# A recurrent scan with two steps per loop pass, a copied drive tile and moved sums of squares

## The chip, the cores and the metric

One core of one Trainium2 chip runs the whole program. The metric is the device time of one execution in microseconds (us); the kernel before and the changed kernel are run on the same kind of chip, and the median of several executions counts.

## The reference, cut to what matters

The input `x` (32 sequences of 32 steps, 256 wide) drives a recurrence of two coupled states q and p, both 32 x 256, integrated by one Runge-Kutta step of fourth order per time step. What the scan gives is then the input of an attention block and of a mixture of eight experts; the result is added to `x`. Only the recurrence is touched by the change:

```
def _derivative(q, p, drive, coupling, bias):
    i_couple = jnp.tanh(q) @ coupling.T
    dq = q - q ** 3 / 3.0 - p + drive + i_couple + bias
    dp = EPSILON * (q + ALPHA - BETA * p)
    return (dq, dp)

def _rk4_step(q, p, drive, coupling, bias):
    dq1, dp1 = _derivative(q, p, drive, coupling, bias)
    dq2, dp2 = _derivative(q + 0.5 * DT * dq1, p + 0.5 * DT * dp1, ...)
    dq3, dp3 = _derivative(q + 0.5 * DT * dq2, p + 0.5 * DT * dp2, ...)
    dq4, dp4 = _derivative(q + DT * dq3, p + DT * dp3, ...)
    q_next = clip(q + DT / 6.0 * (dq1 + 2 * dq2 + 2 * dq3 + dq4))
    p_next = clip(p + DT / 6.0 * (dp1 + 2 * dp2 + 2 * dp3 + dp4))
```

Each step needs the one before it, so the 32 steps run one after the other, and in each the four stages do.

## The kernel before, in words

The program is written engine by engine; semaphores with absolute counts order the engines. Ahead of the scan, SyncE (SP in the profile) loads the inputs of the scan, then the attention weights. GpSimd (POOL, lines 454 to 464) scales the first half of the drive and adds the bias, VectorE (DVE, line 717) the second half. Then comes the scan, after it the norm (from line 567 on ScalarE, 777 on VectorE, 1116 on TensorE), attention, routing and the experts.

The state lies turned: 128 partitions hold 32 columns of each quarter of the width, so one state is a tile of 128 x 64 (`W` is 64). In the scan, TensorE sums everything that is linear into PSUM, one bank per stage (`SUM_BANK`) and one for the rest of the p update (`REST_BANK`). There are three kinds of matmul on TensorE:

- `add` (line 1052, the matmul at 1055) adds a tile times a number: the matrix is a scaled unit matrix, cut into four pieces of 32 columns, so an `add` is four matmuls. In the trace each of these matmuls stands as two records, so an `add` is eight.
- `couple(k)` (line 1059, the matmul at 1067) adds tanh(q) times the coupling: sixteen matmuls, 32 records.
- `close(k)` (line 1071) waits for the cubic term `kap` of VectorE, adds it, and signals ScalarE and VectorE that stage k is done.

At the head of a step one matmul with a whole 128 x 128 unit matrix (line 1075, two records) puts the drive of step t, read straight out of the drive array at a computed address, into bank 0 and starts that bank. Then come `couple(0)`, which waits for ScalarE's tanh of the new state, the `add` of r ("minus", which waits for VectorE's r), the `add` of the scaled state ("lin1"), and `close(0)`. Behind it stand `square_sums` (line 1034, the matmul at 1038: two matmuls of one column, four records, that sum the squares of the state for a later norm; they wait for every ScalarE instruction of the step before), four `add`s, `couple(1)`, `close(1)`, and so on to `close(3)` and the `add` of q4, the last of the step, which lets VectorE compute r.

ScalarE (ACT, from line 532) does for each stage a tanh and a square out of PSUM and in two of them a copy of a piece of the weights (line 542, work for a later stage of the kernel that is spread over the steps). After the fourth stage it does tanh and square of the new state, waits for VectorE's `qscaled`, copies the state into the array `trace` (line 556) and squares it once more into `sq_norm` (line 558). All of these but the weight copies have line 538, that of the helper.

VectorE (from line 719) does in a step `kap1` (line 753: min of the square with a constant, times the state), `w` (drive minus r), three `lead` tiles (737), then for each stage the cubic term (744), the state (740) and a piece of the weights (749); at the end r (771, waits for the `add` of q4) and `qscaled` (773, waits for the square of ScalarE).

Every engine works strictly in the order written. TensorE, VectorE and ScalarE each have a loop in hardware with one step per pass (`STEPS = 1`; ScalarE has two loops, of 4 and 28 steps), so each engine branches back once a step.

Of the kernel before, what the change touches and what calls it, by code (L numbers as in the profile page):

```python
# [17 lines left out]
STEPS = 1  # L18
# [38 lines left out]
def combine():  # L57
# [20 lines left out]
    "lin1": LAST + LAST / STAGE[0],  # L78
# [75 lines left out]
def build(nc, drive_in, x_tok, cond, coupling_t, coefs, bias, ln_w, ff_ln_w, wqkv, wo, gate_w, w1, w3, w2, table, out):  # L154
    ctx = ExitStack()
    with ctx:
# [36 lines left out]
        drive = sb("drive", [P, T, W])  # L193
# [57 lines left out]
        def rk():  # L251
            return rk_room.take(W)
# [5 lines left out]
        w_sb, r_sb = rk(), rk()  # L258
# [110 lines left out]
        DVE0, ACT0 = 2, 4  # L369
# [9 lines left out]
        DVE_AT = numbered("kap1 w lead2 lead3 lead4 kap2 q2 kap3 q3 kap4 q4 r qscaled")  # L379
        ACT_AT = numbered("tanh2 sq2 tanh3 sq3 tanh4 sq4 tanh1 sq1 trace norm")  # L380
# [73 lines left out]
        def _(pool):  # L454
# [4 lines left out]
            pool.wait_ge(in_rk, 16 * N_RK_IN)  # L459
            nc.gpsimd.tensor_scalar(bias_now, bias_sb, BETA, -ALPHA, ALU.mult, ALU.add).then_inc(bias_ok, 1)  # L460
# [58 lines left out]
        def _(act):  # L519
# [11 lines left out]
            nc.scalar.activation(sq_norm, q_start, ACT.Square).then_inc(rk_act, 1)  # L531
            def steps(r):
                for t in (r * STEPS + k for k in range(STEPS)):
                    def dve_at(name):
                        act.wait_ge(rk_dve, t * RK_DVE + DVE0 + DVE_AT[name])

                    def do(out, src, func, **kw):
                        nc.scalar.activation(out, src, func, **kw).then_inc(rk_act, 1)  # L538

                    def high(i):  # L540
                        src, hl, n = PIECES[i]
                        nc.scalar.activation(hl[:, 0, ds(t * n, n)], src[:, ds(t * n, n)], ACT.Copy).then_inc(wh_ok, 1)

                    for k in range(1, 4):
                        act.wait_ge(rk_mm, t * 4 + k)
                        made = bank[SUM_BANK[k - 1]][:, 0:W]
                        do(tanh_sb, made, ACT.Tanh, scale=STAGE[k - 1])
                        do(sq_sb, made, ACT.Square, scale=STAGE[k - 1])
                        if k <= len(PIECES):
                            high(k - 1)  # L550
                    act.wait_ge(rk_mm, t * 4 + 4)
                    made = bank[SUM_BANK[3]][:, 0:W]
                    do(tanh_sb, made, ACT.Tanh, scale=LAST)
                    do(sq_sb, made, ACT.Square, scale=LAST)
                    dve_at("qscaled")
                    do(trace[:, :, :].rearrange("p c (b t) -> p c b t", t=T)[:, :, :, ds(t, 1)],
                       q_scaled.rearrange("p (c b o) -> p c b o", c=DC, o=1), ACT.Copy, scale=LAST)
                    do(sq_norm, q_scaled, ACT.Square, scale=LAST)

# [144 lines left out]
        def _(dve):  # L704
# [9 lines left out]
            ts(q_scaled, q_start, 1.0 / LAST, None, ALU.mult).then_inc(rk_dve, 1)  # L714
            dve.wait_ge(bias_ok, 1)
            driven = drive[:, 0:T, :].rearrange("p t (c b) -> p c t b", c=DC)
            ts(driven[:, 1], driven[:, 1], BETA, bias_now[:, 1:2], ALU.mult, ALU.add).then_inc(drive_ok, 1)
            dve.wait_ge(drive_ok, 2)
            with dve.Fori(0, T // STEPS) as r:
                for t in (r * STEPS + k for k in range(STEPS)):  # L720
# [30 lines left out]
                    act_was("sq1")  # L751
                    dve.wait_ge(rk_dve, t * RK_DVE + DVE0)
                    do("kap1", stt(kap, sq_sb, CLAMP * CLAMP, q_scaled, ALU.min, ALU.mult))
# [19 lines left out]
                    do("qscaled", ts(q_scaled, bank[SUM_BANK[3]][:, 0:W], CLAMP / LAST, -CLAMP / LAST, ALU.min, ALU.max))  # L773
                    assert done == list(DVE_AT)

# [254 lines left out]
        def _(pe):  # L1030
# [11 lines left out]
            pe.wait_ge(drive_ok, 2)  # L1042
            pe.wait_ge(scale_ok, len(COEFFICIENTS))
            with pe.Fori(0, T // STEPS) as r:
                for t in (r * STEPS + k for k in range(STEPS)):
# [13 lines left out]
                    def couple(k):  # L1059
                        if k == 0:  # L1060
                            pe.wait_ge(rk_act, t * RK_ACT + ACT0 + ACT_AT["tanh1"] - RK_ACT)
                        else:
                            act_at(f"tanh{k + 1}")
                        for c, to in itertools.product(range(DC), range(DC)):
                            for j in range(QN):
                                at_col = j * W + to * B
                                mm(bank[SUM_BANK[k]][j * B:(j + 1) * B, to * B:(to + 1) * B],  # L1067
                                   coupling_sb[:, c, at_col:at_col + B], tanh_sb[:, c * B:(c + 1) * B],
                                   start=False, stop=False, skip_group_check=True)

                    def close(k):
# [3 lines left out]
                    mm(bank[SUM_BANK[0]][:, 0:W], scale_of["w"], drive[:, ds(t, 1), :].rearrange("p a b -> p (a b)"),  # L1075
                       start=True, stop=False, skip_group_check=True)
# [3 lines left out]
                    pe.wait_ge(rk_dve, t * RK_DVE + DVE0)  # L1080
                    add(SUM_BANK[0], "lin1", q_scaled)
                    close(0)

                    pe.wait_ge(rk_act, t * RK_ACT + ACT0)
                    square_sums(t)
                    add(REST_BANK, "r_in_r", r_sb, start=True)
                    add(REST_BANK, "q1_in_r", q_scaled)
                    dve_at("lead2")
                    add(SUM_BANK[1], "w", lead2, start=True)
                    add(SUM_BANK[1], "r_in_2", r_sb)  # L1090
# [21 lines left out]

                    dve_at("q4")
# [291 lines left out]
```

## Time and profile before

| what | value |
|---|---|
| median of 3 runs | 657.32 us (655.42 to 660.61) |
| the profiled execution, its own time | 656.97 us |
| its span, first to last instruction | 654.9 us |
| around the span | 2.1 us |
| mean granted TensorE clock | 0.923 |
| the scan, from the first matmul to the table load behind it | 11.07 to 169.51 us |

The rows further down are of the profiled execution. PE is the matmul part of TensorE, PEld its weight loads, DVE VectorE, ACT ScalarE, POOL GpSimd; a q behind the name means the sequencer of that engine. An entry of the timeline merges like instructions that follow each other: it gives the start, the time to the end of the last of them, and their number behind the x; what stands in brackets is the idle time of the engine ahead of it, and which instruction ended it. In the chain "issue" is time in which the engine waited for nothing that the profile shows.

### The profile page before, as it was taken

To read this page: it belongs to the slowest core of one execution; us is meant where nothing else is said; L and a number is where in the kernel's file an instruction comes from. 1 tells how busy PE (TensorE), PEld (TensorE's weight loads), DVE (VectorE), ACT (ScalarE), POOL (GpSimd) and SP (SyncE) were. 2 spreads that over 40 slices of the span, in tenths; PEclk is the share of its full clock that TensorE was granted. 3 is DMA by queue.
4 is the path that set the end of the run, shared out by engine and by line. 5 is a ranking of instruction groups with operands and counts; after the bars stand their busy time and mean duration, and the time that the engine had idled before them with its cause. 6 is when DMAs were issued, how large, how long until landed. Compare 5 with 4: busy or idle time off the path is not lost.

```text
span 654.9 us, 30459 instructions
## 1 busy us (share of the span) xinstructions
PE 560.5 (86%) x12643; PEld 455.4 (70%) x12644; DVE 300.6 (46%) x850; ACT 217.1 (33%) x675; POOL 121.7 (19%) x97
## 2 busy tenths in 40 slices
PE   2899999999696698979877833999999999999992
PEld 2788888888586687879777822466666666666662
DVE  2466666666487838758653265112222222122220
ACT  3344444444453544634632220112212112122120
POOL 1000000000053432514400002022322313213211
PEclk9799999999797898989996665899999999999997
DMA  8300000000400000000040062225655612112113
GB/s 302 139 1 0 0 0 0 0 0 0 170 0 3 1 1 2 2 3 0 1 168 1 1 236 93 73 59 157 200 184 172 220 24 32 18 30 32 16 24 81
DMA packets 21304, 40.03 MB, mean 61 GB/s; under 512 B 1936, under 2 KB 15504, under 8 KB 20880
## 3 DMA queue, kind: packets, MB, share of 16 engines
q1 hardware_dynamic: 16816, 33.53, 14.5%
q0 software_dynamic: 4464, 6.16, 5.6%
q8 instruction: 18, 0.29, 0.2%
q14 instruction: 6, 0.05, 0.0%
HBM read 34.44 MB, written 6.29 MB: 62 GB/s over the span
## 4 chain that ended last, share of the span: by engine, by line
PE 72%; issue 10%; DVE 8%; POOL 3%; ACT 3%; DMA 2%; POOLq 0%; SPq 0%; DVEq 0%; ACTq 0%
PE bank L1311 22%; PE bank L1055 13%; PE bank L1331 10%; PE bank L1067 7%; PE bank L1210 6%; PE bank L1320 3%; POOL work L475 3%; PE bank L1075 2%; DVE split_inputs L852 2%; PE bank L1133 2%; DVE work L818 1%; PE bank L1172 1%; DVE work L813 1%; PE bank L1195 1%; ACT split_inputs L606 1%
## 5 line engine op out<-in xcount | busy, mean ns | idle before, releaser
L1311 PE MATMUL bank<-work 128*128 x368 | 149.0, 549 | 2.0 <-ACT work L680 1.2
L1055 PE MATMUL bank<-work 128*32 128x64 f32 x5120 | 109.8, 227 | 3.2 <-issue 3.2
L1311 PEld LDWEIGHTS bank<-work 128*128 128x128 f32 x368 | 68.9, 194 | 57.7 <-issue 56.3
L475 POOL TENSOR_TENSOR work<-work 128x512 f32<-128x512 f32 x40 | 53.1, 1332 | 259.9 <-DVE work L818 259.9
L1055 PEld LDWEIGHTS bank<-work 128*32 128x32 f32 x5120 | 85.1, 112 | 4.0 <-issue 3.3
L1331 PE MATMUL bank<-work 128*128 x322 | 73.4, 380 | 0.5 <-ACT work L690 0.5
L1133 PE MATMUL bank<-split_inputs,split_weights 128*128 128x256 f32 x480 | 65.6, 299 | 4.4 <-DVE split_inputs L808 3.5
L538 ACT ACTIVATE work<-bank 128x64 f32<-128x64 f32 x256 | 43.3, 221 | 77.7 <-PE bank L1055 77.7
L1133 PEld LDWEIGHTS bank<-split_inputs,split_weights 128*128 128x128 f32 x480 | 63.4, 207 | 5.6 <-issue 4.4
L514 POOL DMA_INDIRECT sum<-work,target_i x23 | 36.4, 1584 | 163.8 <-DVE work L1015 160.8
L1331 PEld LDWEIGHTS bank<-work 128*128 128x128 f32 x322 | 59.4, 190 | 7.9 <-issue 0.8
L1067 PE MATMUL bank<-work 128*32 128x32 f32 x4096 | 62.4, 200 | 0.0
L586 ACT ACTIVATE work<-bank 64x512 f32<-64x512 f32 x80 | 47.4, 592 | 41.0 <-DVE work L813 39.5
L690 ACT ACTIVATE work<-bank 128x512 f32<-128x512 f32 x23 | 13.7, 597 | 134.7 <-PE bank L1320 134.7
L1067 PEld LDWEIGHTS bank<-work 128*32 128x32 f32 x4096 | 51.0, 112 | 3.8
L1004 DVE TENSOR_TENSOR work<-work,bank 128x448 f32<-128x448 f32 x46 | 28.6, 621 | 53.0 <-PE bank L1311 44.6
L1210 PE MATMUL bank<-split_weights,split_inputs 128*128 128x256 f32 x384 | 50.4, 293 | 0.0
L1210 PEld LDWEIGHTS bank<-split_weights,split_inputs 128*128 128x128 f32 x384 | 49.1, 201 | 0.0
L818 DVE TENSOR_TENSOR work<-work,const 128x512 f32<-128x512 f32 x40 | 41.6, 1044 | 10.6 <-ACT work L586 10.6
L1010 DVE COPY work<-bank 128x384 f32<-128x384 f32 x23 | 12.8, 557 | 72.6 <-PE bank L1320 72.6
L492 POOL DMA_INDIRECT work<-normed_rows,token_i x24 | 26.8, 1116 | 77.7 <-DVE target_i L993 59.6
L1015 DVE TENSOR_SCALAR work<-bank,slot_gate 128x256 f32<-128x256 f32 x23 | 11.1, 484 | 63.1 <-PE bank L1331 63.1
(142 smaller groups left out, 581.6 us busy)
## 6 DMA issues: line engine op xcount, KB each, us to landing
work<-w SPq DMA_DIRECT2D x24, 896.0 KB, 6.6
work<-wqkv SPq DMA_DIRECT2D x1, 2688.0 KB, 13.5
work<-wo SPq DMA_DIRECT2D x1, 1792.0 KB, 17.7
drive<-drive_in SPq DMA_DIRECT2D x1, 1024.0 KB, 6.1
normed_rows<-trace SPq DMA_DIRECT2D x1, 1024.0 KB, 11.3
trace<-x_tok SPq DMA_DIRECT2D x1, 1024.0 KB, 5.2
sum<-drive SPq DMA_DIRECT2D x1, 1024.0 KB, 4.7
work<-wqkv SPq DMA_DIRECT2D x1, 384.0 KB, 6.7
```

Of the source, the lines that this page charges most:

```text
L475: tt(rotated(hp), by_head(rope_a[:, hp % ROPE_BUFFERS, :]), by_head(swapped[:, hp % ROPE_BUFFERS, :]), ALU.add).then_inc(rot_ok, 1)
L514: nc.gpsimd.indirect_dma_start(out=sum_dram, out_offset=bass.IndirectOffsetOnAxis(ap=target_i[:, s:s + 1], axis=0), in_=y_sb[:, s % 2, :], ...
L538: nc.scalar.activation(out, src, func, **kw).then_inc(rk_act, 1)
L586: nc.scalar.activation(swapped[64 * half:64 * half + 64, hp % ROPE_BUFFERS, :], src, ACT.Copy).then_inc(swap_ok, 1)
L818: tt(by_t(half), by_t(half), sin_b, ALU.mult).then_inc(b_ok, 1)
L1004: tt(hidden[:, h * FH:(h + 1) * FH], silu[:, h * FH:(h + 1) * FH], bank[2 * h + 1][:, 0:FH], ALU.mult).then_inc(hidden_ok, 1)
L1055: last = mm(bank[to][own, 0:W], scale_of[scale][:, own], x, start=start, stop=stop, skip_group_check=True)
L1067: mm(bank[SUM_BANK[k]][j * B:(j + 1) * B, to * B:(to + 1) * B], coupling_sb[:, c, at_col:at_col + B], tanh_sb[:, c * B:(c + 1) * B], start ...
L1133: last = mm(out, stat_of(a), move_of(b), start=(at == 0), stop=(at == n - 1))
L1210: last = mm(bank[3][:, 0:D], o_hl[:, a, h, :], wo_hl[:, b, h, :], start=False, stop=(h == H - 1 and a == 1), skip_group_check=True)
L1311: last = mm(bank[2 * h + m][:, 0:FH], rows_t[:, c, :], weights(turn, (m * DC + c) * FF + h * FH, FH), start=(c == 0), stop=(c == DC - 1))
L1331: last = mm(bank[7][:, 0:D], hidden_t[:, f, :], weights(turn, 2 * DC * FF + f * D, D), start=(f == 0), stop=(f == FC - 1))
```

## The change

- TensorE, VectorE and ScalarE take two steps per loop pass.
- The matmul of line 1075 is gone. ScalarE, as the last of its instructions in a step, copies the next step's drive into a small tile `drive_now`; TensorE adds it with an `add` of four matmuls behind `couple(0)` and behind the `add` of r. That `add` waits until ScalarE has done everything of the step before, the new copy included. The drive array gets one more step of zeros (a memset by GpSimd) for the copy of the last step, and one copy stands ahead of the loop.
- The `add` "lin1" is gone: its term goes into the cubic. VectorE computes `limited` (the limited square plus a constant) as the last instruction of a step, and `kap1` is then the product of two tiles, which waits for `limited` instead of for ScalarE's square.
- `square_sums` moves from behind `close(0)` to behind `close(3)`, ahead of the `add` of q4.
- Behind `close(0)`, the `add` of r into bank 1 changes places with that of `lead2`.

```diff
--- before.py
+++ after.py
@@ -15,7 +15,8 @@
 ds = bass.ds
 
 P = 128
-STEPS = 1
+STEPS = 2
+PE_STEPS = 2
 FIRST = 4
 B, T, D = 32, 32, 256
 DC = D // P
@@ -75,7 +76,6 @@
 COEFFICIENTS = {
     "w": 1.0 / BETA,
     "minus": -1.0 / BETA,
-    "lin1": LAST + LAST / STAGE[0],
     "kap1": -LAST / 3.0,
     "kap2": -STAGE[0] / 3.0,
     "kap3": -STAGE[1] / 3.0,
@@ -190,7 +190,7 @@
         raw, room = work[:, 0:RAW], work[:, RAW:RAW + ROOM]
         const = sb("const", [P, C_END])
         trace = sb("trace", [P, DC, TOK])
-        drive = sb("drive", [P, T, W])
+        drive = sb("drive", [P, T + 1, W])
         ln_sb = sb("ln_sb", [P, DC])
         ffw_row = sb("ffw_row", [P, D])
         gate_sb = sb("gate_sb", [P, DC, E])
@@ -255,7 +255,7 @@
         q2, q3, q4 = rk(), rk(), rk()
         sq_sb, sq_norm, kap = rk(), rk(), rk()
         lead2, lead3, lead4 = rk(), rk(), rk()
-        w_sb, r_sb = rk(), rk()
+        w_sb, r_sb, limited, drive_now = rk(), rk(), rk(), rk()
         unit_sb = rk_room.take(P + 1)
         scale_of = {n: rk_room.take(P) for n in COEFFICIENTS}
         bias_sb = rk_room.take(DC)
@@ -366,7 +366,7 @@
         block = ctx.enter_context(nc.Block())
 
         N_RK_IN = 4
-        DVE0, ACT0 = 2, 4
+        DVE0, ACT0 = 3, 5
         SUM_BANK, REST_BANK = (0, 1, 3, 4), 5
         N_ATTN = 2
 
@@ -376,8 +376,8 @@
 
         SCALED_BY_DVE = list(COEFFICIENTS.items())[::2]
         SCALED_BY_ACT = list(COEFFICIENTS.items())[1::2]
-        DVE_AT = numbered("kap1 w lead2 lead3 lead4 kap2 q2 kap3 q3 kap4 q4 r qscaled")
-        ACT_AT = numbered("tanh2 sq2 tanh3 sq3 tanh4 sq4 tanh1 sq1 trace norm")
+        DVE_AT = numbered("kap1 w lead2 lead3 lead4 kap2 q2 kap3 q3 kap4 q4 r qscaled limited")
+        ACT_AT = numbered("tanh2 sq2 tanh3 sq3 tanh4 sq4 tanh1 sq1 trace norm drive")
         RK_DVE, RK_ACT = len(DVE_AT), len(ACT_AT)
         NORM_BANK = (0, 1, 3, 7)
         LOGIT_BANK = (2, 4)
@@ -457,6 +457,7 @@
             for s in (xcur_ok, rot_ok, y_free, y_free):
                 pool.sem_inc(s, 1)
             pool.wait_ge(in_rk, 16 * N_RK_IN)
+            nc.gpsimd.memset(drive[:, T, :], 0.0).then_inc(drive_ok, 1)
             nc.gpsimd.tensor_scalar(bias_now, bias_sb, BETA, -ALPHA, ALU.mult, ALU.add).then_inc(bias_ok, 1)
             pool.wait_ge(bias_ok, 1)
             driven = drive[:, 0:T, :].rearrange("p t (c b) -> p c t b", c=DC)
@@ -529,6 +530,8 @@
             act.wait_ge(rk_act, 2)
             act.sem_inc(rk_act, 1)
             nc.scalar.activation(sq_norm, q_start, ACT.Square).then_inc(rk_act, 1)
+            act.wait_ge(drive_ok, 3)
+            nc.scalar.activation(drive_now, drive[:, 0, :], ACT.Copy).then_inc(rk_act, 1)
             def steps(r):
                 for t in (r * STEPS + k for k in range(STEPS)):
                     def dve_at(name):
@@ -556,6 +559,7 @@
                     do(trace[:, :, :].rearrange("p c (b t) -> p c b t", t=T)[:, :, :, ds(t, 1)],
                        q_scaled.rearrange("p (c b o) -> p c b o", c=DC, o=1), ACT.Copy, scale=LAST)
                     do(sq_norm, q_scaled, ACT.Square, scale=LAST)
+                    do(drive_now, drive[:, ds(t + 1, 1), :].rearrange("p a b -> p (a b)"), ACT.Copy)
 
             act.wait_ge(in_first, 16 * N_ATTN)
             with act.Fori(0, FIRST // STEPS) as r:
@@ -712,10 +716,12 @@
 
             ts(r_sb, q_start, BETA, -ALPHA, ALU.mult, ALU.add).then_inc(rk_dve, 1)
             ts(q_scaled, q_start, 1.0 / LAST, None, ALU.mult).then_inc(rk_dve, 1)
+            dve.wait_ge(rk_act, 2)
+            ts(limited, sq_sb, CLAMP * CLAMP, -3.0 - 3.0 / STAGE[0], ALU.min, ALU.add).then_inc(rk_dve, 1)
             dve.wait_ge(bias_ok, 1)
             driven = drive[:, 0:T, :].rearrange("p t (c b) -> p c t b", c=DC)
             ts(driven[:, 1], driven[:, 1], BETA, bias_now[:, 1:2], ALU.mult, ALU.add).then_inc(drive_ok, 1)
-            dve.wait_ge(drive_ok, 2)
+            dve.wait_ge(drive_ok, 3)
             with dve.Fori(0, T // STEPS) as r:
                 for t in (r * STEPS + k for k in range(STEPS)):
                     done = []
@@ -748,9 +754,8 @@
                         dve.wait_ge(wh_ok, t * len(PIECES) + i + 1)
                         tt(hl[:, 1, ds(t * n, n)], src[:, ds(t * n, n)], as_f32(hl[:, 0, ds(t * n, n)]), ALU.subtract).then_inc(wl_ok, 1)
 
-                    act_was("sq1")
                     dve.wait_ge(rk_dve, t * RK_DVE + DVE0)
-                    do("kap1", stt(kap, sq_sb, CLAMP * CLAMP, q_scaled, ALU.min, ALU.mult))
+                    do("kap1", tt(kap, limited, q_scaled, ALU.mult))
                     do("w", tt(w_sb, drive[:, ds(t, 1), :].rearrange("p a b -> p (a b)"), r_sb, ALU.subtract))
                     own("w")
                     lead(1, lead2)
@@ -771,6 +776,7 @@
                     do("r", ts(r_sb, bank[REST_BANK][:, 0:W], CLAMP * BETA - ALPHA, -CLAMP * BETA - ALPHA, ALU.min, ALU.max))
                     act_at("sq1")
                     do("qscaled", ts(q_scaled, bank[SUM_BANK[3]][:, 0:W], CLAMP / LAST, -CLAMP / LAST, ALU.min, ALU.max))
+                    do("limited", ts(limited, sq_sb, CLAMP * CLAMP, -3.0 - 3.0 / STAGE[0], ALU.min, ALU.add))
                     assert done == list(DVE_AT)
 
 
@@ -1039,10 +1045,10 @@
                 return last
 
             pe.wait_ge(in_rk, 16 * N_RK_IN)
-            pe.wait_ge(drive_ok, 2)
+            pe.wait_ge(drive_ok, 3)
             pe.wait_ge(scale_ok, len(COEFFICIENTS))
-            with pe.Fori(0, T // STEPS) as r:
-                for t in (r * STEPS + k for k in range(STEPS)):
+            with pe.Fori(0, T // PE_STEPS) as r:
+                for t in (r * PE_STEPS + k for k in range(PE_STEPS)):
                     def dve_at(name):
                         pe.wait_ge(rk_dve, t * RK_DVE + DVE0 + DVE_AT[name])
 
@@ -1066,28 +1072,24 @@
                                 at_col = j * W + to * B
                                 mm(bank[SUM_BANK[k]][j * B:(j + 1) * B, to * B:(to + 1) * B],
                                    coupling_sb[:, c, at_col:at_col + B], tanh_sb[:, c * B:(c + 1) * B],
-                                   start=False, stop=False, skip_group_check=True)
+                                   start=(k == 0 and c == 0 and to == 0), stop=False, skip_group_check=True)
 
                     def close(k):
                         dve_at(f"kap{k + 1}")
                         add(SUM_BANK[k], f"kap{k + 1}", kap, stop=True).then_inc(rk_mm, 1)
 
-                    mm(bank[SUM_BANK[0]][:, 0:W], scale_of["w"], drive[:, ds(t, 1), :].rearrange("p a b -> p (a b)"),
-                       start=True, stop=False, skip_group_check=True)
                     couple(0)
                     pe.wait_ge(rk_dve, t * RK_DVE + DVE0 + DVE_AT["r"] - RK_DVE)
                     add(SUM_BANK[0], "minus", r_sb)
-                    pe.wait_ge(rk_dve, t * RK_DVE + DVE0)
-                    add(SUM_BANK[0], "lin1", q_scaled)
+                    pe.wait_ge(rk_act, t * RK_ACT + ACT0)
+                    add(SUM_BANK[0], "w", drive_now)
                     close(0)
 
-                    pe.wait_ge(rk_act, t * RK_ACT + ACT0)
-                    square_sums(t)
                     add(REST_BANK, "r_in_r", r_sb, start=True)
                     add(REST_BANK, "q1_in_r", q_scaled)
+                    add(SUM_BANK[1], "r_in_2", r_sb, start=True)
                     dve_at("lead2")
-                    add(SUM_BANK[1], "w", lead2, start=True)
-                    add(SUM_BANK[1], "r_in_2", r_sb)
+                    add(SUM_BANK[1], "w", lead2)
                     couple(1)
                     close(1)
 
@@ -1110,6 +1112,7 @@
                     couple(3)
                     close(3)
 
+                    square_sums(t)
                     dve_at("q4")
                     add(REST_BANK, "q4_in_r", q4, stop=True).then_inc(rest_mm, 1)
```

## Rows read from the trace of the kernel before

**Rows 1.** The page's chain of work that ended last, shares by engine.

```profile
PE 72%; issue 10%; DVE 8%; POOL 3%; ACT 3%; DMA 2%; POOLq 0%; SPq 0%; DVEq 0%; ACTq 0%
```

**Rows 2.** Busy time by stretch: steps 3 to 31 (29 steps), second step, last step.

```profile
27.20:163.93 136.73, 131.44 (x8526) 121.02 (x8527) 87.64 (x436) 63.90 (x349) 0.00 (x0) 1.00 0.00 0
...
21.00:27.00 6.00, 6.00 (x297) 5.67 (x294) 2.95 (x15) 2.21 (x13) 0.00 (x0) 0.66 0.20 66
...
164.00:169.00 5.00, 4.46 (x294) 4.11 (x294) 3.29 (x17) 2.23 (x13) 0.00 (x0) 1.00 0.08 15
```

**Rows 3.** The chain through one step, in order of time: start, us, what.

```profile
154.32 0.18 issue
154.51 0.43 PE bank L1075 x2
...
155.71 0.14 PE bank L1038 x3
```

**Rows 4.** Timeline of that step, TensorE's matmuls, VectorE and ScalarE.

```profile
153.87 0.45 PE L1055 MATMUL bank<-work 128*32 128x64 f32 x16
154.25 0.34 ACT L538 ACTIVATE work<-bank 128x64 f32<-128x64 f32 x2 [0.69 <-PE bank L1055]
154.39 0.22 DVE L771 TENSOR_SCALAR work<-bank 128x64 f32<-128x64 f32 x1 [0.44 <-PE bank L1055]
...
154.63 0.23 DVE L773 TENSOR_SCALAR work<-bank 128x64 f32<-128x64 f32 x1
...
154.96 0.32 ACT L538 ACTIVATE trace<-work 128x64 f32 x1 [0.37 <-DVE work L773]
...
155.12 0.22 DVE L753 SCALAR_TENSOR_TENSOR work<-work 128x64 f32<-128x64 f32 x1 [0.26 <-DVE work L773]
155.13 0.24 ACT L538 ACTIVATE work<-work 128x64 f32<-128x64 f32 x1
155.14 0.57 PE L1055 MATMUL bank<-work 128*32 128x64 f32 x24
155.26 0.22 DVE L754 TENSOR_TENSOR work<-drive,work 128x64 f32<-128x64 f32 x1
...
155.78 0.34 ACT L538 ACTIVATE work<-bank 128x64 f32<-128x64 f32 x2 [0.41 <-PE bank L1055]
...
156.89 0.34 ACT L538 ACTIVATE work<-bank 128x64 f32<-128x64 f32 x2 [0.52 <-PE bank L1055]
...
157.16 0.46 PE L1067 MATMUL bank<-work 128*32 128x32 f32 x32
...
157.92 0.34 ACT L538 ACTIVATE work<-bank 128x64 f32<-128x64 f32 x2 [0.50 <-PE bank L1055]
...
158.96 0.34 ACT L538 ACTIVATE work<-bank 128x64 f32<-128x64 f32 x2 [0.69 <-PE bank L1055]
```

**Rows 5.** ScalarE's tanh and square of one step, each: ns min/median/max.

```profile
L538 ACT ACTIVATE work<-bank x11: 218/223/223, 153.2 to 159.0; 128x64 f32<-128x64 f32 x11
```

**Rows 6.** TensorE's branch at the end of a pass: ns min/median/max.

```profile
L1044 PEldq COMPARE_BRANCH  x31: 207/215/238, 20.6 to 163.5; - x31
```

**Rows 7.** Timeline ahead of the scan, in its first step and behind it.

```profile
0.33 0.12 POOL L1399 MEMSET const-uint8-127<- 128x1 uint8 x1
...
9.10 1.67 POOL L463 TENSOR_SCALAR drive<-drive,work 128x1024 f32<-128x1024 f32 x1
...
19.00 1.17 PE L1055 MATMUL bank<-work 128*32 128x64 f32 x34 [3.16 <-issue]
...
169.51 1.28 ACT L567 ACT_TABLE_LOAD   x1
```

**Rows 8.** The attention loop: one pass by engine, its branch, the matmul behind.

```profile
292.27:334.69 42.42, 36.93 (x586) 35.00 (x577) 30.23 (x43) 20.90 (x40) 14.27 (x11) 0.97 0.00 1
...
L1237 PEldq COMPARE_BRANCH  x2: 83/160/236, 292.3 to 334.7; - x2
...
293.19 0.79 PE L1133 MATMUL bank<-split_inputs,split_weights 128*128 128x256 f32 x2 [0.62 <-DVE split_inputs L808]
```

## The prediction

> **What bounds the kernel now.** I read the page's chain first: TensorE carries 72% of it, with 10% that nothing explains [rows 1]. Then the stretches: from the third step on the clock is full, no transfer runs, TensorE is busy for 131.44 of 136.73 us, and a step takes 136.73 / 29 = 4.715 us [rows 2]. Then the chain through one step: it never leaves TensorE, and its front looks like pure loss, 0.18 us of issue and 0.43 us of the drive matmul, 0.61 us in all [rows 3]. That chain names one of two lanes, though. A busy TensorE hides who else would be just as late, so the timeline has to be read lane by lane [rows 4].
>
> The step that begins with tanh at 154.25 has four stages. From tanh to tanh they take 1.53 (154.25 to 155.78), 1.11 (to 156.89), 1.03 (to 157.92) and 1.04 us (to 158.96), together 4.71 [rows 4]. Stages three and four are chains through three engines: tanh, square, cubic, close. TensorE waits in them: `couple(2)` starts at 157.16, which is the end of tanh (156.89 + 0.22, [rows 5]) plus 0.05. So a stage takes 1.03 at least, and the second has only 1.11 - 1.03 = 0.08 to give. The first, at 1.53, is where the change works.
>
> In that first stage three lanes meet at `close(0)`. TensorE: eight records take 0.12 (24 records last 0.57, 16 last 0.45), so of the 24 records from 155.14 the eight of `kap1` begin at 155.14 + 0.24 = 155.38. VectorE: r 154.39, `qscaled` 154.63, `kap1` 155.12 to 155.34, plus the same 0.05 is 155.39. The two lanes are level, to 0.01 us. ScalarE: copy to `trace` at 154.96, `sq_norm` 155.13 to 155.37; before the change only the sums of squares need that, and these start later [rows 4]. So shortening TensorE's lane alone brings nothing, and lengthening ScalarE's matters once something ahead of `close(0)` waits for it.
>
> **The change, part by part.** All times below are those of the same step, moved.
>
> *Loop passes and the drive matmul.* The branch costs TensorE's sequencer 0.215 us [rows 6] and the front 0.61 [rows 3]. Without either, `couple(0)` starts at tanh's end plus 0.05, 154.25 + 0.22 + 0.05 = 154.52, against 154.51 + 0.43 = 154.94 now. With the 0.46 that `couple(2)` lasts from 157.16 and 0.12 for the `add` of r, TensorE is through by 155.10; in a step that still begins with a branch, at most 0.215 later. What follows waits longer than that, so I cost both at nothing; the cover is the wait for the drive copy below. If that cover were gone, the `kap1` lane would still hold `close(0)`.
>
> *Sums of squares.* They leave the stretch behind `close(0)`, where they cost 0.14 [rows 3], and stand ahead of the `add` of q4. There TensorE waits for tanh anyway, but VectorE's r waits for that `add`: r moves from 154.39 to 154.53. VectorE issues 0.14 apart (155.12 to 155.26), so `qscaled` moves from 154.63 to 154.67 only, because it had been waiting for the square of ScalarE. Cost 0.04 on what hangs on `qscaled`; bounds 0 (TensorE overlaps them) and 0.14. Gain behind `close(0)`: at most the 0.08 that the second stage has above its chain; bounds 0 and 0.08, I take 0.08, since 0.14 us of matmuls leave and two later stages show what remains.
>
> *`limited` and `kap1`.* `limited` follows `qscaled` by 0.14, 154.81 to 155.03; `kap1` waits for it and runs 155.07 to 155.29, at TensorE by 155.34. With VectorE's branch, whose whole idle time ahead of `kap1` is 0.26 now, it is 155.56 at the latest. Both are ahead of what follows, so the added instruction and the half of the branches that go are worth nothing here. The `add` "lin1" (0.12) goes and the `add` of the drive (0.12) comes: even.
>
> *The drive copy.* This sets my sum. TensorE's `add` of the drive stands ahead of `kap1`, and it waits for every ScalarE instruction of the step before, of which the copy is the last. Queued behind that wait on TensorE are the drive, `kap1`, and by them the next tanh and everything. On ScalarE the copy stands behind the copy to `trace` and `sq_norm`, which stand behind `qscaled`:
>
> - `qscaled` 154.67 + 0.23 = 154.90;
> - copy to `trace` 0.10 later, as now (154.86 to 154.96): 155.00;
> - `sq_norm` 0.17 later (154.96 to 155.13): 155.17;
> - the drive copy: no row shows it. Nearest is `sq_norm`, SBUF to SBUF in the same shape: 0.24 long, issued 0.17 after the one ahead. So 155.34 to 155.58;
> - at TensorE 0.05 later, 155.63; eight records of the drive, so `kap1` begins at 155.75.
>
> That is 155.75 against 155.38, +0.37 in the first stage. Bounds for the copy: tanh and square are issued 0.34 - 0.22 = 0.12 apart and last 0.22, which takes off 0.07; if it waited until `sq_norm` has ended (155.41) it would be 0.07 later.
>
> *Sum.* +0.37 - 0.08 = +0.29 per step. There are 31 passages from one step to the next. In the first of them the clock is low (0.66 in that stretch, [rows 2]) and TensorE's matmuls are longer, so that they cover the copy; I count it as 0. 30 x 0.29 = 8.7 us. At the start a memset, about the 0.12 us of another on POOL, stands ahead of the 1.67 us drive instruction [rows 7]; at the end the last copy holds the table load at 169.51 back by 0.17. Together 0.3. The sum is +9.0 us on the profiled execution's own 656.97: 666.0. The median of the runs shown is 0.35 above that execution, which is inside their scatter, and I leave it at 666.
>
> *Ends of the sum.* Low: the squares delay nothing (-0.04) and the copy is quick (-0.07), so 0.37 - 0.11 - 0.08 = 0.18, times 30 and 0.3 gives 662.7. High: the copy is late (+0.07), the second stage gives nothing back (+0.08), 0.44 x 30 + 0.3 = 13.5, 670.5. One cost stands apart: in the first step TensorE stood still for 3.16 us with no cause shown, while the big loads ran [rows 7]. A loop body twice as long has a second half that is also met for the first time in those microseconds: 0 to 3.16 more, I take 0 because these loads are over by the second step's start but for little, and keep 673.7 as the high end.
>
> **The rivals.**
>
> *The copy is in time (faster).* If ScalarE needed no more than 0.27 us from the end of `qscaled` to the end of the copy (154.90 to 155.17, which is 0.05 and eight records, 0.12, ahead of `kap1`) instead of the 0.68 above, `kap1` at 155.34 would set `close(0)`: 0.04 earlier than now, and 0.08 behind it, 0.12 x 30 = 3.6, 653.7 with the ends. For it: ScalarE is idle over half of the scan. Against: the three instructions hang on `qscaled` in order, and their rows add up. Its larger form, that the 0.61 us front goes in every step, is 18.3 us, 639: it is what the chain [rows 3] suggests, and the level lane of `kap1` speaks against it.
>
> *Long loop body (much slower).* TensorE would have to bring in its program again at each of the 15 branches taken, at up to the 3.16 us of the one stall seen: 666 + 47 = 713. Against it stands the attention loop, 586 records a pass against 294 in a scan step [rows 2, 8]: its taken branch took 236 ns, and the matmul behind was held by VectorE. The Trainium skill, "Runtime: NRT & Kernel Launch", section "Instruction fetch mechanics", says that a taken branch to a place outside the window now held forces a fetch before execution can go on, which speaks against a longer loop. By that rule the sum would be the 713; the trace does not bear it out at 586 records, which is what two scan steps make.
>
> *The clock falls (much slower).* The new wait opens some 0.6 us of idle TensorE in each step. At the clock of the second step, 6.0 us against 4.715, 30 steps would cost 39 us: 705. The 29 steps with small gaps all ran at 1.00 [rows 2].
>
> **How the numbers follow.** The forecast, a drive copy that comes too late, gets 0.82; 0.72 of that lies over 1% above 657.32 (over 663.9, about what a measurement of this kernel can tell from no change) and 0.10 below that line, near its low end. The copy in time gets 0.06, nearly all within 1%; its larger form 0.05, faster; the long body 0.04 and the clock 0.02, both slower; 0.01 is left over, put with faster. Faster 0.06, same 0.16, slower 0.78. The likeliest case's own range is 662.7 to 673.7; the range given starts lower, at 659, for a copy cheaper than its nearest rows.
>
> **What would show it.** Right: a step of about 5.0 us; TensorE idle some 0.5 us ahead of eight records of the drive in every step, ended by ScalarE's copy; `kap1` finished by VectorE well before it is used; first stage about 1.9, second 1.03; no gain from the passes without a branch, so odd and even steps alike. Wrong: a step at or below 4.7 us, the drive's records directly behind those of r, or a stall at every second step.

## The result, and the profile after

The changed kernel takes 666.66 us in the median of four runs (663.66 to 669.8), the kernel before 658.38 in the same comparison; the ratio is 1.0129, 95% interval 1.0087 to 1.0171 (worked out from the single runs, so that a ratio here need not be the quotient of two medians). The profiled execution is the shortest of the four, 663.66 us with a span of 661.8.

Timeline of one step of the changed kernel, the lanes that answer to [rows 4]; L776 is r, L778 `qscaled`, L779 `limited`, L758 `kap1`, L1044 the sums of squares:

```profile
154.33 0.26 PE L1044 MATMUL bank<-work 128*32 128x1 f32 x4
...
154.42 0.31 PE L1061 MATMUL bank<-work 128*32 128x64 f32 x8
154.58 0.34 ACT L541 ACTIVATE work<-bank 128x64 f32<-128x64 f32 x2 [0.70 <-PE bank L1061]
154.82 0.22 DVE L776 TENSOR_SCALAR work<-bank 128x64 f32<-128x64 f32 x1 [0.55 <-PE bank L1061]
...
154.85 0.46 PE L1073 MATMUL bank<-work 128*32 128x32 f32 x32
154.96 0.21 DVE L778 TENSOR_SCALAR work<-bank 128x64 f32<-128x64 f32 x1
155.09 0.18 DVE L779 TENSOR_SCALAR work<-work 128x64 f32<-128x64 f32 x1
...
155.13 0.34 PE L1061 MATMUL bank<-work 128*32 128x64 f32 x8
155.29 0.32 ACT L541 ACTIVATE trace<-work 128x64 f32 x1 [0.37 <-DVE work L779]
155.31 0.23 DVE L758 TENSOR_TENSOR work<-work 128x64 f32<-128x64 f32 x1
155.45 0.24 ACT L541 ACTIVATE work<-work 128x64 f32<-128x64 f32 x1
...
155.59 0.24 ACT L541 ACTIVATE work<-drive 128x64 f32 x1
...
155.89 0.88 PE L1061 MATMUL bank<-work 128*32 128x64 f32 x48 [0.42 <-ACT work L541]
156.38 0.34 ACT L541 ACTIVATE work<-bank 128x64 f32<-128x64 f32 x2 [0.55 <-PE bank L1061]
...
157.42 0.34 ACT L541 ACTIVATE work<-bank 128x64 f32<-128x64 f32 x2 [0.44 <-PE bank L1061]
```

The reader is to see three things. `couple(0)` starts at 154.85, 0.05 behind the end of tanh: the drive matmul and the branch are gone from the front. `kap1` is done at 155.54. And TensorE, through with r at 155.47, stands for 0.42 us until the copy of ScalarE has ended at 155.83, and only then runs the drive, `kap1` and what follows. The first stage takes 1.80 us (154.58 to 156.38) instead of 1.53, the second 1.04 instead of 1.11.

Over 29 steps, by engine (as [rows 2]), and who TensorE waited for in them:

```profile
37.54:179.82 142.28, 126.23 (x8440) 112.19 (x8430) 87.86 (x464) 68.08 (x377) 0.00 (x0) 1.00 0.00 1
```

```profile
PE bank L1061 <- ACT work L541: 11.3, 29, 0.4
PE bank L1073 <- ACT work L541: 2.5, 14, 0.2
```

A step is 142.28 / 29 = 4.906 us against 4.715, and the wait for the copy (the first of the two lines) is there in each of 29 steps. That is 30 x 0.19 = 5.7 us.

The rest lies at the start of the scan. TensorE's stalls there, in the timeline of the changed kernel:

```profile
19.11 0.58 PE L1061 MATMUL bank<-work 128*32 128x64 f32 x26 [2.71 <-issue]
...
24.89 1.49 PE L1061 MATMUL bank<-work 128*32 128x64 f32 x43 [2.70 <-issue]
...
29.03 0.50 PE L1073 MATMUL bank<-work 128*32 128x32 f32 x21 [1.04 <-issue]
```

Before, there was one, of 3.16 [rows 7]. Now the first is 2.71, and two more, 3.74 us together, stand in the second step: 6.45 in all, 3.29 more than before. The DMA queue q8, which carries instructions, moved this from 12 to 35 us, first before, then changed (packets, MB, share):

```profile
q8 instruction: 2, 0.03, 0.5%
```

```profile
q8 instruction: 4, 0.07, 1.2%
```

The table load behind the scan came at 180.39 instead of 169.51, 10.9 us later: 5.5 in the 29 steps, 3.3 in the stalls, 0.6 because TensorE started at 11.71 instead of 11.07 (the loads landed 0.46 later, and the memset stands ahead of the drive instruction), 0.15 for the last copy, and 1.3 left over in the first three steps, which I put to the lower clock there (0.70 from 11.71 to 32.41, against 0.79 from 11.07 to 27.66 before; 0.88 in the third step, against 1.00). The span grew by 6.9 only, since the stretch from there to the first gather of the experts took 229.7 instead of 232.2 us and the experts 251.7 instead of 253.1, with granted clocks of 0.86 and 0.97 against 0.84 and 0.96. The instructions there are the same; in the kernels below the same stretch took between 230.1 and 235.6, so this difference is not put to the change. The median of the runs lies 3 us above the execution that was profiled.

### The profile page after: what moved, and what is told of

The parts are those of the page before. It is cut to its first block, busy times and chain, and to the rows that moved or that the text cites. A ratio compares the mean times of both kernels' runs of the same rounds, so it can differ in the third digit from the quotient of the medians.

```text
span 661.8 us, 30237 instructions
## 1 busy us (share of the span) xinstructions
PE 552.5 (83%) x12579; PEld 444.1 (67%) x12580; DVE 301.2 (46%) x883; ACT 221.7 (33%) x707; POOL 121.5 (18%) x98
## 4 chain that ended last, share of the span: by engine, by line
PE 68%; issue 10%; DVE 9%; ACT 6%; POOL 2%; DMA 2%; POOLq 0%; DVEq 0%; SPq 0%; ACTq 0%
PE bank L1314 21%; PE bank L1061 13%; PE bank L1334 10%; PE bank L1213 6%; PE bank L1073 5%; PE bank L1136 3%; ACT work L541 3%; PE bank L1323 3%; DVE split_inputs L858 2%; POOL work L476 2%; DVE work L824 1%; DVE work L819 1%; PE bank L1198 1%; ACT split_inputs L610 1%; DMA drive<-drive_in 1%
## 5 line engine op out<-in xcount | busy, mean ns | idle before, releaser
L1061 PE MATMUL bank<-work 128*32 128x64 f32 x5120 | 113.8, 228 | 17.3 <-ACT work L541 11.9
L1061 PEld LDWEIGHTS bank<-work 128*32 128x32 f32 x5120 | 85.8, 113 | 24.3 <-ACT work L541 17.1
L1073 PEld LDWEIGHTS bank<-work 128*32 128x32 f32 x4096 | 48.4, 114 | 25.4 <-ACT work L534 11.4
```

What stands on the lines that cost most here:

```text
L1061: last = mm(bank[to][own, 0:W], scale_of[scale][:, own], x, start=start, stop=stop, skip_group_check=True)
```

## The experiments

The time of a step below is always the distance from the state copy of the third step to that of the 32nd, by 29, in the profile.

**The copy early on ScalarE** (e1).

```diff
-ACT_AT = numbered("... tanh1 sq1 trace norm drive")
+ACT_AT = numbered("... tanh1 sq1 drive trace norm")
...
-pe.wait_ge(rk_act, t * RK_ACT + ACT0)
+pe.wait_ge(rk_act, t * RK_ACT + ACT0 + ACT_AT["drive"] - RK_ACT)
 add(SUM_BANK[0], "w", drive_now)
...
+pe.wait_ge(rk_act, t * RK_ACT + ACT0)
 square_sums(t)
```

> The changed kernel, with ScalarE's drive copy ahead of the wait for qscaled, behind the square of the new state; TensorE waits for the copy alone. Theory (the copy, last on ScalarE, holds close(0) back): the idle time ahead of the drive's records goes, kap1 sets close(0) again at 1.00 us behind tanh in a step without a branch on VectorE and 1.15 with one, against 1.43 now; the steps fall from 4.91 to some 4.48 and 4.63, mean 4.56, 30 x 0.35 = 10.5 us less than the changed kernel, about 656; the two stalls in the second step stay. Rival (the step is long because of limited and the moved sums of squares, the copy merely ends late): steps stay at 4.9, time 666.

659.92 us, ratio to before 1.0045 (1.0015 to 1.0074). The step fell from 4.906 to 4.662, alternating 4.59 and 4.73. The theory holds in its mechanism: the copy last on ScalarE cost 0.24 us a step, net of what this kernel loses elsewhere. It had promised 4.56. The timeline of a step with a branch on VectorE shows why:

```profile
153.07 0.34 ACT L541 ACTIVATE work<-bank 128x64 f32<-128x64 f32 x2 [0.69 <-PE bank L1061]
153.29 0.26 ACT L541 ACTIVATE work<-drive 128x64 f32 x1
153.40 0.23 DVE L776 TENSOR_SCALAR work<-bank 128x64 f32<-128x64 f32 x1 [0.64 <-PE bank L1061]
...
153.67 0.19 DVE L779 TENSOR_SCALAR work<-work 128x64 f32<-128x64 f32 x1
...
154.03 0.23 DVE L758 TENSOR_TENSOR work<-work 128x64 f32<-128x64 f32 x1 [0.17 <-DVE work L779]
```

The copy is over at 153.55, long before it is needed. Now r (L776), behind the sums of squares, starts 0.33 behind tanh and no longer 0.24, and the lane r, `qscaled`, `limited`, branch, `kap1` sets `close(0)`. That r comes later has a likely reason in the wait for ScalarE, which now stands directly ahead of the sums: they begin 0.21 behind the first record of `kap4` (152.68 to 152.89), and 0.14 in the changed kernel (154.19 to 154.33). The second stage keeps 1.03. The stalls at the start stayed, 2.70, 2.54, 0.77 and 2.33.

**One step per pass on TensorE.** (e2)

```diff
-PE_STEPS = 2
+PE_STEPS = 1
```

> The changed kernel with one step per pass on TensorE, two on ScalarE and VectorE. Theory (TensorE stands still when it meets the second half of its long body for the first time, 2.70 and 1.04 us): these two stalls go, the one in the first step stays, the later steps keep 4.91 since the wait for the copy covers the branch; 3.5 to 4.5 us less than the changed kernel, 662 to 663. Rival (the stalls come from the loads and not from the length of the body): the stalls stay in the second step and the time is 666 or, with 15 more branches at 0.07 us, 667.

661.41 us, 1.0065 (1.0037 to 1.0093), 5.3 less in the median than the changed kernel, somewhat more than the theory had. The step is 4.908: the branch in every step costs nothing while the copy is late. One stall is left, of 2.98, and q8 moved two packets from 12 to 35 us, as in the kernel before. Timeline of TensorE:

```profile
19.13 0.59 PE L1061 MATMUL bank<-work 128*32 128x64 f32 x26 [2.98 <-issue]
```

**The kernel before, two steps per pass on TensorE.** (e3)

```diff
-with pe.Fori(0, T // STEPS) as r:
-    for t in (r * STEPS + k for k in range(STEPS)):
+with pe.Fori(0, T // 2) as r:
+    for t in (r * 2 + k for k in range(2)):
```

> The kernel before with two steps per pass on TensorE and nothing else of the change. Theory: the second step gets the stalls of the changed kernel, +3.7 us, and the later steps stay within 0.05 us of 4.715 because kap1 is level with TensorE: 660 to 662. Rival (the front of the step, 0.61 us of issue and drive matmul, is a real cost, and each branch saved gives 0.2 us): steps alternate by 0.2 us, 16 x 0.2 = 3.2 us less, which hides the stalls: 657 to 658.

664.15 us in the median (658.19 to 669.12; the ratio leaves the longest out), 1.0062 (1.0032 to 1.0092). The step is 4.700, only 0.015 shorter, so the branch was indeed covered; the drive matmul stayed in this kernel, so this run does not show that its part of the front was. q8 moved four packets, with nothing but TensorE's loop changed. Behind the first stall (3.26) stand three, all in the second step and larger than expected; the third step, 5.98 long, has none but a clock of 0.71:

```profile
24.76 0.75 PE L1055 MATMUL bank<-work 128*32 128x64 f32 x17 [2.27 <-issue]
...
29.35 0.27 PE L1055 MATMUL bank<-work 128*32 128x64 f32 x2 [1.30 <-issue]
...
33.53 0.31 PE L1055 MATMUL bank<-work 128*32 128x64 f32 x5 [2.34 <-issue]
```

**The sums of squares behind close(0) again.** (e4)

```diff
 close(0)
+square_sums(t)
...
-square_sums(t)
 dve_at("q4")
```

> The changed kernel with the sums of squares behind close(0) again. Theory: r comes 0.10 us earlier, but qscaled waits for the square of ScalarE as before, so the copy and close(0) gain 0.02 at most, and the second stage goes back from 1.04 to 1.11: steps 4.96 to 4.98, 2 us more than the changed kernel, 668 to 669. Rival (the squares in front of the add of q4 delay what hangs on r by their whole 0.10 to 0.14): steps 4.85, 2 us less, 664 to 665.

668.26 us, 1.0151 (1.0126 to 1.0176), but the step is 4.908, to 0.002 that of the changed kernel. The first theory's time was met, but not its steps, so neither theory is right: in this kernel, where the copy is late, it does not matter where the sums stand. Timeline, three tanh in a row:

```profile
152.68 0.34 ACT L541 ACTIVATE work<-bank 128x64 f32<-128x64 f32 x2 [0.70 <-PE bank L1061]
...
154.49 0.34 ACT L541 ACTIVATE work<-bank 128x64 f32<-128x64 f32 x2 [0.55 <-PE bank L1061]
...
155.52 0.34 ACT L541 ACTIVATE work<-bank 128x64 f32<-128x64 f32 x2 [0.45 <-PE bank L1061]
```

The first stage is 1.81, and the second 1.03 although the squares stand in it. In the kernel before the wait for ScalarE stands directly ahead of the sums; here it stands ahead of the drive. The sums begin 0.04 behind the last record of `kap1`, and 0.11 in the kernel before; whether the late copy or the missing wait makes that difference, these runs do not separate.

**Copy early, one step per pass on TensorE, squares behind close(0).** (e5: the edits of e1, e2 and e4; the wait for ScalarE goes with the squares and stands directly ahead of them)

> The changed kernel with three edits: the drive copy early on ScalarE, one step per pass on TensorE, the sums of squares behind close(0) again. Theory (with the copy out of the way the lane of r, qscaled, limited and kap1 sets close(0), and the sums of squares ahead of the add of q4 hold r back by 0.2 us): r starts 0.13 to 0.14 us behind tanh instead of 0.33, kap1 comes 0.10 to 0.15 earlier than with the copy early alone, its steps of 4.59 and 4.73 become 4.48 and 4.63, mean 4.56; no stall in the second step; 653 to 655. Rival (the squares cost in either place what they cost in the other, since behind close(0) they hold the second stage at 1.11): mean stays at 4.64 to 4.66, 656 to 657.

653.12 us, 0.9939 (0.9911 to 0.9968): faster than the kernel before. The time is that of the theory, but the step is 4.642, 4.59 and 4.69, as the rival had it:

```profile
151.31 0.34 ACT L541 ACTIVATE work<-bank 128x64 f32<-128x64 f32 x2 [0.69 <-PE bank L1061]
151.44 0.22 DVE L776 TENSOR_SCALAR work<-bank 128x64 f32<-128x64 f32 x1 [0.44 <-PE bank L1061]
...
152.71 0.34 ACT L541 ACTIVATE work<-bank 128x64 f32<-128x64 f32 x2 [0.29 <-PE bank L1061]
...
153.83 0.34 ACT L541 ACTIVATE work<-bank 128x64 f32<-128x64 f32 x2 [0.54 <-PE bank L1061]
```

r starts 0.13 behind tanh and the first stage takes 1.40, but the second takes 1.12, against 1.03 in e1: the squares cost in the second stage what they cost elsewhere. So the step gains only 0.02 on e1. The larger gain lies at the start, where one stall of 3.35 stands instead of 8.34 in four.

**The kernel before, big weight loads late.** (e6)

```diff
 for signal, lo, hi in ((in_first, 0, FIRST), (in_attn, FIRST, T)):
+    if lo:
+        sp.wait_ge(rk_mm, 4)
```

> The kernel before; SyncE issues the two big weight loads (4.5 MB) only when TensorE has closed its first step. Theory (TensorE's stall in a step that it meets for the first time comes from those loads running beside it): the 3.16 us stall of the first step goes and the clock rises earlier; 3 to 5 us less than before, 654. Rival (TensorE stalls there whatever else moves): the stall stays, time 658 or above, since the loads land later.

653.04 us, 0.9931 (0.9907 to 0.9954). From the first matmul to the state copy of the second step it takes 12.06 us at a clock of 1.00, against 16.59 us at 0.79 before. Stretches, this kernel and the one before:

```profile
11.93:23.99 12.06, 11.66 (x601) 10.76 (x604) 6.05 (x30) 4.01 (x23) 0.00 (x0) 1.00 0.40 138
```

```profile
11.07:27.66 16.59, 13.23 (x600) 12.45 (x604) 5.98 (x30) 4.00 (x23) 0.00 (x0) 0.79 0.66 275
```

The stall is gone though the same two instruction packets move, so the stall needs the loads beside it. The first packet starts 2.9 us behind the first matmul here (14.8), and 5.6 before (16.7).

**Copy early, one step, squares behind close(0), loads late.** (e7: e5 and e6)

> The kernel with the copy early, one step per pass on TensorE and the squares behind close(0), and the two big weight loads only when TensorE has closed its first step. Theory: the gains add, the shorter steps and the stall that goes, 7 to 9 us less than the kernel before, 649 to 651. Rival (the late loads push the loop's fifth step, which waits for them): a wait of ScalarE ahead of that step, and no gain over the same kernel with early loads.

651.39 us, 0.9896 (0.9857 to 0.9935), the step 4.646, one stall of 1.07 left. That the gains of e5 and e6 do not add in full is not shown: 0.9939 x 0.9931 is 0.9870, inside this interval. In the profiles the table load behind the scan comes 3.2 us earlier than before in e5, 3.9 in e6 and 6.7 here, so in the scan they nearly add; the stretch behind it was 235.1 us here, in e5 232.6.

**The changed kernel, big loads late.** (e8: the wait of e6 with 8 in place of 4)

> The changed kernel as it is; SyncE issues the two big weight loads only when TensorE has closed its second step, so that both halves of the long body are met with no big load running. Theory: the stalls of 2.71, 2.70 and 1.04 us go, some 6 us; the loads land late by the fifth step, 1 to 2 us of wait; 661 to 663. Rival (a long body stalls by itself): the stalls of the second step stay, 665 or above.

664.46 us, 1.0120 (1.0073 to 1.0166). No stall in the first step, two short ones in the second, and in the fifth ScalarE waits for the loads:

```profile
20.17 0.88 PE L1063 MATMUL bank<-work 128*32 128x64 f32 x44 [0.72 <-issue]
...
23.93 0.39 PE L1075 MATMUL bank<-work 128*32 128x32 f32 x23 [1.69 <-issue]
...
39.34 0.34 ACT L543 ACTIVATE work<-bank 128x64 f32<-128x64 f32 x2 [2.73 <-DMA work<-wo]
```

The stalls shrink from 6.45 to 2.41 us, but do not go: a long body stalls the first time even with no big load beside it (DMA share 0.02 and a clock of 1.00 from 17 to 24 us), and the loads then come too late by 2.73. Of the two expectations each holds in part.

**kap1 in one instruction again.** (e9: e7 without `limited`, with the `add` "lin1" behind that of the drive)

```diff
-do("kap1", tt(kap, limited, q_scaled, ALU.mult))
+do("kap1", stt(kap, sq_sb, CLAMP * CLAMP, q_scaled, ALU.min, ALU.mult))
```

> The best kernel so far (copy early, one step per pass on TensorE, squares behind close(0), late loads), with kap1 in one instruction again, the add lin1 behind that of the drive, and no limited. Theory (limited is a third link of 0.14 us and more in the lane r, qscaled, limited, kap1, which sets close(0) there; lin1 costs TensorE 0.12 us in a wait): steps without a branch on VectorE fall from 4.59 to 4.49, those with one stay at 4.69, mean 4.59; 1.5 us less, 649 to 650. Rival (TensorE is the limit, and eight more records cost 0.12): steps of 4.65 to 4.75, 653.

652.5 us, 0.9904 (0.9880 to 0.9927). The step grew from 4.646 to 4.692: 4.59 without a branch, 4.79 with one. By its steps the theory falls, and the rival has the direction, but only the steps with a branch grew. One step without a branch, from `qscaled` (L780) to the third stage, and then one with:

```profile
140.05 0.23 DVE L780 TENSOR_SCALAR work<-bank 128x64 f32<-128x64 f32 x1
...
140.31 0.23 DVE L760 SCALAR_TENSOR_TENSOR work<-work 128x64 f32<-128x64 f32 x1
...
140.55 0.24 ACT L544 ACTIVATE work<-work 128x64 f32<-128x64 f32 x1
...
140.92 0.25 PE L1045 MATMUL bank<-work 128*32 128x1 f32 x3
140.98 0.34 ACT L544 ACTIVATE work<-bank 128x64 f32<-128x64 f32 x2 [0.19 <-PE bank L1062]
...
142.21 0.34 ACT L544 ACTIVATE work<-bank 128x64 f32<-128x64 f32 x2 [0.64 <-PE bank L1062]
...
144.64 0.23 DVE L780 TENSOR_SCALAR work<-bank 128x64 f32<-128x64 f32 x1
...
145.23 0.23 DVE L760 SCALAR_TENSOR_TENSOR work<-work 128x64 f32<-128x64 f32 x1 [0.36 <-DVE work L780]
```

Without a branch the theory's lane is there: `kap1` (L760) begins 0.26 behind `qscaled`, in e7 0.36, and the first stage takes 1.30 (139.68 to 140.98) instead of 1.40. The second takes it back, 1.23 instead of 1.12: the sums of squares (L1045) wait for every ScalarE instruction of the step before, of which `sq_norm` ends only at 140.79; they start at 140.92, and what stands behind them is held up. So `limited` does cost 0.10 here, and the place of the sums hides it. With a branch `kap1` begins 0.59 behind `qscaled`, in e5 0.48 (156.27 to 156.75), and the first stage takes 1.62 instead of 1.52: where VectorE turns its loop, `limited` does not lengthen that lane.

**Four steps per pass on VectorE and ScalarE, squares in the third stage.** (e10: e9 with these two)

```diff
-STEPS = 2
+STEPS = 4
...
+pe.wait_ge(rk_act, t * RK_ACT + ACT0)
+square_sums(t)
 close(2)
```

> The same, with four steps per pass on VectorE and ScalarE, and the sums of squares between couple(2) and close(2), where TensorE waits for the cubic term. Theory (VectorE's branch costs its 0.2 us in each step that has one; in the third stage the squares lie in a wait of 0.1 us): three steps of 4.41 and one of 4.61, mean 4.46, 5 us less than the best kernel so far, 646. Rival (the third stage grows by what the second gives back): mean 4.55, 649.

648.65 us, 0.9848 (0.9819 to 0.9876), the fastest of all: the step is 4.57, three of 4.48 and one of 4.80. The tanh of one step without a branch:

```profile
145.69 0.34 ACT L544 ACTIVATE work<-bank 128x64 f32<-128x64 f32 x2 [0.69 <-PE bank L1062]
...
147.00 0.34 ACT L544 ACTIVATE work<-bank 128x64 f32<-128x64 f32 x2 [0.20 <-PE bank L1062]
148.04 0.34 ACT L544 ACTIVATE work<-bank 128x64 f32<-128x64 f32 x2 [0.45 <-PE bank L1062]
149.16 0.34 ACT L544 ACTIVATE work<-bank 128x64 f32<-128x64 f32 x2 [0.59 <-PE bank L1062]
```

First stage 1.31, second 1.04, third 1.12: the squares cost 0.08 in the third stage too, as the rival had it. Against a step of e9 without a branch (1.30, 1.23, 1.03, 1.03) the second stage gives back 0.19, the 0.08 of the squares and 0.11 of their wait for `sq_norm`.

## Why the prediction came out as it did

The forecast of 666.0 stands against 666.66. The direction and the main mechanism were right; that the two agree so closely is luck. The steps cost 3 us less than the sum had, the start of the scan some 5 us more, the profiled execution made up 4 behind the scan, and the median lies 3 above that execution.

- *Which lane ends first.* Right. The drive's records wait for the copy in every step and `kap1` is ready 0.3 us before the copy; e1 takes the wait away and 0.24 us of each step with it.
- *The copy's price.* Mis-sized: +0.37 in the first stage, measured +0.27 (1.80 against 1.53). From tanh to the end of the copy I had 155.58 - 154.25 = 1.33; it is 155.83 - 154.58 = 1.25, since `qscaled` moved by nothing (0.38 behind tanh, as before) instead of 0.04, and the copy followed `sq_norm` by 0.14, not 0.17. The sum per step is +0.19, not +0.29: 5.7 us, not 8.7. It lies at the low end given, 0.18. And the first passage between steps, put at nothing because longer matmuls would cover the copy, waited too: TensorE stood 0.34 us for ScalarE ahead of the drive at 21.76.
- *Sums of squares.* Their move was taken to give 0.08 in the second stage, and the second stage did fall by 0.07; but e4, with the squares back in it, kept 1.03. So in the changed kernel the move is not needed for it, and the size came right without the cause being shown. With the copy early the move is worth it: 1.03 in e1, 1.12 in e5, where the squares stand in the second stage again, behind their wait. The swap of r and `lead2` behind `close(0)` had no term in the sum, and shows nothing: 1.12 in e5 with the new order, 1.11 before with the old.
- *Branches and front.* Right that the branches are worth nothing here: e2 has one on TensorE in every step and the same 4.908; e3 saves every second one and gains 0.015. For the drive matmul no run shows it by itself: each kernel without it has the copy in its place.
- *A longer body at the start.* This step failed: I took 0 of a range of 0 to 3.16, because the loads would be over. The stalls of the second step cost 3.74, those of the scan 3.29 more in all than before, just over the end of the range, and the clock was 0.50 in that step (21.16 to 32.41). The loads were over but for the start of that step, as I had it, but that was no reason for nothing: from 23.2 to 30 us nothing but instruction packets moved, and the stall of 1.04 lies there; and e8 has 2.41 in the second step without any big load. e2 gives 5.3 us back in the median.
- *The rivals.* "The copy in time" was priced at 0.12 us a step under the kernel before; e1 reached 0.05, e5 0.07. "The long body" at every branch did not happen: from 35 to 180 us no packet went over q8, and the step never alternated. The cost is paid the first time only. The Trainium skill, "Runtime: NRT & Kernel Launch", section "Instruction fetch mechanics", says that instructions come in blocks of 16 KiB by the engine's own queue; the trace agrees in the size, 0.07 MB in four packets. That the stalls are waits for these packets is argued: their number follows TensorE's loop (four in e3, two in e2), and the three stalls of the changed kernel end 2.3 to 2.5 us behind the start of the first three packets (16.8, 22.6 and 26.5). That the big loads lengthen the stall of the first step, e6 shows. The clock stayed at 1.00 in the 29 steps.

What stays open: why in a step of e9 with a branch `kap1` comes 0.11 later than in one of e5, and why the squares start some 0.07 later where their wait for ScalarE stands directly ahead of them.

## What to carry to other kernels

A chain that names one engine throughout does not say that the others have slack: before shortening it, read when each lane arrives at the instruction where they meet. An operand made ahead of time helps only if its maker is not last in a queue that waits for later data; the same copy placed two instructions earlier, with TensorE's loop and the sums put back, turned a loss of 1.3% into a gain of 0.6%. And unrolling has a price where code is met for the first time, which large loads running beside it raise.

## What the runs showed that I had not expected

Holding back 4.5 MB of weight loads until the first step had closed brought the kernel before 4.5 us by the second step, and 0.7% in all, with nothing else changed. VectorE's branch costs a step 0.1 us with `limited` ahead of it (e5: 4.69 against 4.59) and 0.3 without (e10: 4.80 against 4.48); in e9 it shows as 0.2 only, since the wait of the squares takes 0.1 from the steps without a branch.
